# Moving the latent-query transposes of the first attention from the tenth to the seventh slot of a turn

### What is the reference?

```python
nq = _rms(x @ w_cq, g_qnorm)                      # latent queries, 96 wide
q_nope = nq @ w_dq_nope                           # 16 heads x 32
q_rope = _rope(nq @ w_dq_rope, cos, sin)          # 16 heads x 64
ckv = _rms(x @ w_ckv, g_kvnorm)
k1, v1 = [ckv @ w_dk_nope, _rope(x @ w_krope / 16)], ckv @ w_dv
ks, vs = sel @ w_selk (rotated), sel @ w_selv     # 32 selected tokens
kw, vw = x @ w_wink (rotated), x @ w_winv
out = g0 * attn(q, k1, v1, causal) + g1 * attn(q, ks, vs) + g2 * attn(q, kw, vw, causal)
x = x + _layernorm(out @ w_proj)
```

### Which lines change?

In PLAN, "trq" moves from slot 9, which becomes empty, to slot 6, where it stands ahead of the second key rotation "krot_1". ScalarE does its copy of "trq" at the head of its slot, ahead of the exponentials of that slot's unit, where all other tasks stay behind the exponentials. The places of krot_1, s2_23, kn_01 and v_00 in the plan move back by one, and with them the banks that they use; s2t_1 and what follows it keep theirs. Which task waits for which changes so: krot_1 for s2t_0 (was tok), s2_23 for trq (was s2t_0), s2t_1 for kn_01 (was v_00), p2_01 for v_00 (was trq), trq for tok (was kn_01). v_10 waits for s2t_1 as before. FIRST_PLAN already has "trq" in slot 6.

```diff
 PLAN = {
-    1: ["s2_01"], 2: ["krot_0"], 3: ["tok"], 4: ["s2t_0"], 6: ["krot_1"], 7: ["s2_23"], 8: ["kn_01", "v_00"],
-    9: ["trq"], 10: ["s2t_1", "p2_01"], 11: ["v_10"], 12: ["y", "v_01"], 13: ["v_11"], 14: ["qrot_0"], 15: ["qn_0", "qrot_1"],
+    1: ["s2_01"], 2: ["krot_0"], 3: ["tok"], 4: ["s2t_0"], 6: ["trq", "krot_1"], 7: ["s2_23"], 8: ["kn_01", "v_00"],
+    10: ["s2t_1", "p2_01"], 11: ["v_10"], 12: ["y", "v_01"], 13: ["v_11"], 14: ["qrot_0"], 15: ["qn_0", "qrot_1"],
     16: ["qn_1"], 17: ["kn_23", "krot_2"], 18: ["p2_23", "qrot_2"], 19: ["qn_2"], 20: ["krot_3"], 21: ["qn_3"],
@@ phase_attend0, ScalarE @@
                     for s in range(SLOTS):
+                        if "trq" in t.tasks(s):
+                            task("trq", t)
                         if t.mode == "first" and s == SHUFFLE_SLOT:
...
                             last.then_inc(exp_ready, 1)
                         for n in t.tasks(s):
-                            task(n, t)
+                            if n != "trq":
+                                task(n, t)
```

### What does the profiler show before the change?

How to read it: one execution, slowest core, us unless ns; L and a number is a source line. 1 busy time by engine, 2 the same in 40 slices (tenths; PEclk the granted TensorE clock), 3 DMA queues, 4 the chain that set the end, 5 groups by cost and what they waited for, 6 DMA issues and landing times. The chain is left out here.

```text
span 1857.8 us, 35450 instructions
## 1 busy us (share of the span) xinstructions
PE 1655.3 (89%) x10344; PEld 1100.5 (59%) x10360; DVE 1258.0 (68%) x4907; ACT 1084.7 (58%) x3722; POOL 794.0 (43%) x848
## 2 busy tenths in 40 slices
PE   6759999999999999999999999586699996799997
PEld 4436667666666766666666665344456554565665
DVE  5437787777778777777877776615467775366665
ACT  2127777777777777777777777114677774222221
POOL 2425565556556555555655554205244543001011
PEclk8779999999999999999999999576699997699999
DMA  4321222222222222222222220651000000000000
GB/s 158 107 69 45 64 69 52 60 70 62 57 63 69 51 64 68 62 56 64 69 50 63 68 63 14 231 177 52 12 13 6 11 6 1 1 7 12 6 12 12
DMA packets 78994, 102.00 MB, mean 55 GB/s; under 512 B 27169, under 2 KB 35946, under 8 KB 78450
## 3 DMA queue, kind: packets, MB, share of 16 engines
q1 hardware_dynamic: 78450, 99.56, 19.8%
q10 hardware_dynamic: 384, 0.52, 0.1%
HBM read 32.24 MB, written 6.82 MB: 21 GB/s over the span
## 5 line engine op out<-in xcount | busy, mean ns | idle before, releaser
L1042 ACT ACTIVATE at_p<-at_p,at_nm 128x256 f32<-128x256 f32 (+1 forms) x1024 | 456.9, 449 | 217.0 <-DVE at_nm L925 216.9
L791 POOL TENSOR_TENSOR at_p<-at_p,at_rz 128x512 f32<-128x512 f32 x384 | 399.7, 1042 | 397.3 <-DVE at_rz L932 393.3
L1081 PE MATMUL at_psS<-at_kk,at_qT 128*128 128x512 f32 (+1 forms) x1024 | 403.0, 496 | 3.8 <-DVE at_kk L858 3.2
L925 DVE CUSTOM_DVE_ANT_0 at_p<-at_psS,at_e_mask 128x256 f32<-128x256 f32 (+1 forms) x1024 | 313.2, 353 | 124.1 <-PE at_psS L1081 123.4
L1173 PEld LDWEIGHTS at_psT<-main_ident,at_p 128*128 128x128 f32 x1536 | 187.2, 141 | 80.6 <-issue 43.4
L1173 PE MATMUL at_psT<-main_ident,at_p 128*128 128x128 f32 x1536 | 232.4, 274 | 2.0 <-POOL at_p L791 1.9
L1042 ACT ACTIVATION_READ_ACCUMULATOR at_p<-at_p,at_nm 128x1 f32 x1024 | 195.1, 190 | 0.0
L1081 PEld LDWEIGHTS at_psS<-at_kk,at_qT 128*128 128x128 f32 x1024 | 165.2, 191 | 28.4 <-issue 14.4
L1780 POOL TENSOR_TENSOR at_p<-at_p,at_rz 128x512 f32<-128x512 f32 x96 | 99.4, 1041 | 127.0 <-DVE at_rz L1869 126.7
L2280 PE MATMUL moe_ps<-main_xT_all,moe_e_w 128*128 x320 | 147.7, 596 | 2.0 <-PEq L2335 2.0
L2191 ACT ACTIVATE moe_s<-moe_ps,moe_e_b 128x512 f32<-128x512 f32 x80 | 55.0, 688 | 155.1 <-PE moe_ps L2280 155.1
(11 more groups left out here) (299 smaller groups left out, 3057.3 us busy)
## 6 DMA issues: line engine op xcount, KB each, us to landing
at_qT<-at_qst SPq DMA_DIRECT2D x504, 64.0 KB, 2.0
at_kk<-at_kst SPq DMA_DIRECT2D x384, 64.0 KB, 2.0
ffn_w<-w SPq DMA_DIRECT2D x16, 1024.0 KB, 8.7
ks_dram<-l_pT SPq DMA_DIRECT2D x12, 256.0 KB, 4.2
at_ksb<-ks_dram SPq DMA_DIRECT2D x16, 192.0 KB, 2.7
main_resid<-x SPq DMA_DIRECT2D x8, 256.0 KB, 5.6
at_xT<-main_xT_all SPq DMA_DIRECT2D x8, 256.0 KB
out<-moe_out SPq DMA_DIRECT2D x8, 256.0 KB, 2.0
```

What stands on the lines that cost most here:

```text
L791: nc.gpsimd.tensor_tensor(pv, pv, rz[:, r, 0:n_].unsqueeze(2).to_broadcast([128, n_, 512 // n_]), ALU.mult).then_inc(norm_ready, 1)
L925: nc.vector.tensor_tensor_reduce(p[:, s % P_RING, w * i:w * i + w], psS[:, s % 3, w * i:w * i + w], mask[:, 256 - w:256], -1.0, FLT_MAX, A ...
L1042: last = nc.scalar.activation(seg, seg, ACT.Exp, bias=nm[:, r, i:i + 1], scale=-1.0, accum_out=z[:, r, i:i + 1])
L1081: return nc.tensor.matmul(out, lhsT, rhs, start=start, stop=stop, skip_group_check=True)
```

### What were the times without the change?

| | |
|---|---|
| time, median of 3 runs | 1853.2 us (1848.51 to 1855.48) |
| profiled execution | 1859.58 us, span 1857.8 us |
| TensorE, matmul | 1655.3 us busy, 89% |
| VectorE | 1258.0 us busy, 68% |
| ScalarE | 1084.7 us busy, 58% |
| GpSimd | 794.0 us busy, 43% |

### What happened to the run time?

About level: a run takes 0.46% less time than it did.

| | before | changed |
|---|---|---|
| median | 1858.03 us (20 runs, 1848.51 to 1874.76) | 1850.51 us (20 runs, 1848.01 to 1855.22) |
| ratio | | 0.9954, 95% interval 0.9937 to 0.9972 |
| profiled span | 1857.8 us | 1848.7 us |
| from the first to the last copy of xTv, 15 turns | 137.3 to 1109.1: 971.8 us | 135.7 to 1100.5: 964.8 us |
| one turn, v_10 or trq to the same of the next | 65.10 us | 64.66 us |

The kernel is 0.46% faster, between 0.28% and 0.63% (the two medians alone differ by 7.5 us, 0.40%). In the profiled executions 7.0 of the 9.1 us lie in the 15 turns: 0.44 us in each but the first, which gains 0.76 us (61.50 to 60.74 us between its copy of xTv and the next). The rest lies ahead of them (1.6 us) and behind them (0.5 us), in stages that the change leaves alone.

The account below looks back on a forecast made before the run. TensorE was taken to bound a turn of the first attention; of about 1.8 us won by slot 11, v_10's wait would leave 0.5 us per turn, 7.5 us over 15 turns, giving 1845.5 us, between 1838 and 1851.

Parts of the forecast that it names:

- The wait of trq goes, and trq fits in slot 6: TensorE's 1.61 us idle ahead of trq goes; in slot 6 ScalarE's 0.36 us copy fits into 0.74 us idle.
- TensorE waits 0.3 us ahead of s2t_1, for the copy of kn_01: Slot 10: TensorE, arriving earlier without trq, waits some 0.3 us in s2t_1 for ScalarE's copy of kn_01.
- TensorE could start the scores of slot 11 some 1.8 us earlier: Slot 11: TensorE could start its scores about 1.8 us earlier, at 670.4 instead of 672.25.
- Most is taken back in v_10, which waits until VectorE has emptied s2t_1 behind the reciprocal: Slot 11: VectorE's subtraction frees s2t_1's bank at about 672.5, so v_10 starts near 672.6, before near 673.1.
- 0.5 us per turn, 7.5 us in all: First attention: net gain left after v_10's wait, 0.5 us per turn over 15 turns, 0.4% of the time.
- The time, 1845.5 us: Whole kernel: 1845.5 us, between 1838 and 1851; 0.33 for faster by over 0.5%, 0.63 within 0.5%, 0.04 slower.
- The way to the other side: Slots 6 to 10: late copy delays unit 6's exponentials; packed VectorE and ScalarE lose 0.3 us net; about 1857 us.
- A larger gain if VectorE took the wait in slot 10 earlier: Slot 10: VectorE takes the wait earlier than reckoned, giving 1.2 us per turn, or 1835 us.

### Why was the prediction right, and which terms were off?

**The main cause.** The change took away the one long wait of TensorE in a turn, 1.6 us ahead of trq for the psM bank that ScalarE empties by its copy of kn_01, a part of the keys. It gained 0.44 us of it: a turn went from 65.10 to 64.66 us. Some of the rest went in short waits for ScalarE's copies in slot 10, and the most was taken back in slot 11, where v_10, a projection of values, waits 0.93 us for the bank of s2t_1, the scores over the selected tokens; VectorE empties that one behind the reciprocal of unit 9, and the reciprocal waits for ScalarE's exponentials, which the change does not move. This is shown from two sides. With VectorE's s2t_1 put ahead of that reciprocal, the changed kernel's turn fell from 64.66 to 63.47 us and the median to 1829.31 us; with the same order in the kernel before the turn stayed at 65.09 us (65.10 without it). So the wait behind the reciprocal is worth 1.19 us per turn, but only once trq is out of the tenth slot.

In what follows, a time "on the clock of before" is one of the changed kernel's trace with 5.49 us added, which lays the two traces on each other at VectorE's first maximum of unit 5.

**The wait of trq goes, and trq fits in slot 6: right.** TensorE has the same wait of 0.26 us in slot 6 as before, now ahead of trq in place of krot_1. ScalarE does the 0.35 us copy in its idle time and starts unit 6 as late as VectorE lets it, 0.49 us after the copy.

**TensorE waits 0.3 us ahead of s2t_1, for the copy of kn_01: right.** The scores of unit 10 start at 662.36 and give way 0.86 us later, at 663.22; s2t_1 starts at 663.53.

**TensorE could start the scores of slot 11 some 1.8 us earlier: too much.** It is 1.62 us (670.63 on the clock of before, where they started at 672.25). I had reckoned p2_01 (behind s2t_1 in slot 10) and the transposes of slot 10 as going through without a wait; they step by 0.59, 0.55 and 0.47 us where 0.44 us is the pace, because ScalarE's copy of v_00 and its evacuation of unit 5 come just ahead of them. This had no price: it only shortened the wait in v_10.

**Most is taken back in v_10, which waits until VectorE has emptied s2t_1 behind the reciprocal: right in place and cause, and v_10 starts where it was forecast, at 672.58 on the clock of before for 672.6.** The exponentials of unit 9 stand where they stood; the reduction starts at 665.64, on the clock of before at 671.13 (forecast 671.1).

**0.5 us per turn, 7.5 us in all: 0.44 us and 7.0 us.** (The 7.0 us are 14 turns of some 0.44 us and the first with 0.76 us, which the forecast did not tell apart.) v_10 starts 0.54 us earlier, but 0.11 us of that goes in v_10 itself. Behind a wait its two matmuls give way only after 0.97 us (667.09 to 668.06), without one after 0.86 us. The sum left that out. TensorE's weight loads in the changed kernel show where it goes, for the scores of slot 11 and for v_10:

```profile
665.03 0.73 PEld L1084 LDWEIGHTS at_psS<-at_kk,at_qT 128*128 128x128 f32 x4
667.09 0.30 PEld L1084 LDWEIGHTS at_psM<-l_w_val,at_xTv 128*128 128x128 f32 x2 [1.33 <-DVE at_p L865]
```

The first load for the scores starts 0.11 us ahead of their first matmul (665.14), under the transposes before them; that of v_10 starts together with its matmul, at 667.09. The Trainium skill says in "PSUM — Partial Sum Buffer", section "Engine vs sequencer instructions", that a weight load can overlap matmuls in flight while matmuls start and complete in order; the trace agrees for the scores, whose load at 665.03 lies under transposes that last until 665.30.

**The time, 1845.5 us: 1850.51 us, 5 us above it and 0.5 us below the upper end of the range of 1838 to 1851.** The forecast subtracted its gain from a median of 3 runs, 1853.2 us; over 20 runs the kernel before took 1858.03 us. That difference has nothing to do with the change. The two medians lie 7.5 us apart, as forecast, but that they agree so well is partly luck: the turns gave 7.0 us in the profiled executions, and the stage behind the attention, the same code but for the order of VectorE in the rest of the last turn, took 200.6 us in one execution and 216.6 us in another, at a lower granted clock (0.65 for 0.72).

**The way to the other side, a late copy of the queries that delays the exponentials of unit 6 and makes VectorE and ScalarE fall back by 0.3 us more than is won: did not come.** The copy ended 0.49 us ahead of them. The premise, that both engines are packed without a gap from slot 6 to slot 10, was misread for ScalarE. In the kernel before it stands idle ahead of units 7 and 8, each time for VectorE:

```profile
663.26 0.51 ACT L1042 ACTIVATE at_p<-at_p,at_nm 128x256 f32<-128x256 f32 x1 [0.45 <-DVE at_nm L925]
666.85 0.40 ACT L1042 ACTIVATE at_p<-at_p,at_nm 128x128 f32<-128x128 f32 x1 [2.02 <-DVE at_nm L925]
```

VectorE, too, has a gap of 1.21 us, ahead of its evacuation in slot 9 (669.91). It takes the reciprocal of unit 6 at 663.49, 1.1 us after its exponentials end (662.35), so that a copy late by less would not have delayed it there. No run delayed the exponentials, so this stays worked out and not shown. What was run is a copy that comes late for TensorE: with the plan changed and the copy left behind the exponentials of its slot, TensorE waited 0.55 us in slot 7 and the turn was 64.67 us, the same as with the whole change. TensorE had that time to spare before it reached the waits of slot 10. All of the gain in a turn comes from the plan, none from the lines on ScalarE.

**A larger gain if VectorE took the wait in slot 10 earlier, 1.2 us per turn: reached only with another edit.** The changed kernel leaves it at 0.44 us; with s2t_1 emptied ahead of the reciprocal as well a turn was shorter than before by 1.63 us, more than the 1.2 us and about the wait that the change took away.

**What ScalarE has to do with it.** The stretch from the exponentials of unit 8 to those of unit 9 has no gap on ScalarE, though the engine is busy 58% of the whole time. With its copy of kn_01 (0.47 us) moved ahead of the exponentials of unit 8, where it was idle for 2.02 us, the changed kernel's turn fell by that same 0.47 us, to 64.19 us. The Trainium skill advises in "Perfetto Trace Analysis", section "Optimization Strategy", to look for the gaps of the engine in question and for what its semaphores wait on, and then to make that start sooner or end faster. Both edits that did so for v_10 gained here; the gap in trq alone did not say how much of it could be had, since a second one formed right behind it.

**What stays open.** 2.1 of the 9.1 us between the two profiled spans lie outside the turns. Ahead of the turns the six profiled executions differ by up to 2.5 us (135.7 to 138.2 us to the first copy of xTv), with no order that follows the edits, so I put nothing of it down to the change.

### What carries over to other kernels?

When a wait is taken off an engine that all else follows, do not book its length as the gain (here 1.6 us gave 0.44 us); go on through the next tasks and ask for each when its buffer comes free, through the engines that the change leaves alone. Reckon the gain from the start of the first task whose release does not move with it; here that was 0.54 us, less 0.11 us lost in the task itself. Look at what an in-order engine has standing ahead of the emptying of a shared bank: a tiny operation that waits for another engine (here a reciprocal of 0.17 us) can hold back a bank that was full 1.4 us before.

### What did the runs show of the hardware?

The granted clock of TensorE in the stage behind the attention differs from execution to execution, and the time with it. From the last copy of xTv, with the rest of the last turn in it, to the first load of the second attention (columns: us, busy time and instructions of PE, PEld, DVE, ACT, POOL, then PEclk, DMA share, GB/s), the kernel before and the one before with VectorE's other order:

```profile
1109.10:1309.70 200.60, 144.21 (x995) 90.00 (x994) 97.96 (x450) 82.31 (x242) 61.16 (x101) 0.72 0.33 113
```

```profile
1109.80:1326.40 216.60, 161.78 (x995) 94.82 (x993) 96.55 (x450) 82.08 (x241) 60.37 (x101) 0.65 0.31 104
```

The mean granted clock is 0.72 in the first, between the levels of 1.2 and 2.4 GHz, and 0.65 in the second; TensorE is busy 17.6 us longer for the same 995 matmuls, and the stage takes 16.0 us longer. VectorE and ScalarE are busy within 1.5 us of the same. These 16.0 us are about twice the effect of the change. Executions of one kernel differ likewise: of the 25 of the kernel before that the experiments are compared with, the slowest took 1874.56 us at a mean granted clock of 0.919 over the whole span, the quickest 1852.79 us at 0.936. In the turns of the attention the clock is 1.00, the level of 2.4 GHz, and turns that should be equal are so within 0.01 us from one execution to another (65.10 and 65.09 us, 64.66 and 64.67 us); so the length of a turn tells these kernels apart better than the total does.
